# A gated feed-forward kernel: one down product one tile later, the last tile in two column halves, and a reordered opening

## The chip, the cores and the metric

The kernel runs on one core of one Trainium2 chip. The core has five engines with their own instruction streams: TensorE (PE, whose weight loads the trace shows apart as PEld), VectorE (DVE), ScalarE (ACT), GpSimd (POOL) and SyncE (SP). Here SP issues most transfers, and ScalarE some at the start. The metric is device time in microseconds (us), the median of several runs.

## The reference

Cut to what matters; `x` is [16, 256, 256], the conditioning vector 64 wide, FF = 1024:

```
scale = cond @ norm_w.T + 1.0
ms = mean(x * x, axis=-1)
h = x * (scale[:, None, :] * rsqrt(ms + 1e-6))
u = h @ up_w.T                            # up_w: [2 * FF, 256]
val, gate = split(u, 2, axis=-1)
h = val * gelu(gate)                      # exact gelu
hq = round(h * 127 / max|h| per row) / (127 / max|h|)
wq = weights of down_w rounded to -1, 0, 1, times their mean magnitude
y = hq @ wq.T
return y + x
```

## The kernel before

The 4096 rows of x are 32 tiles of 128 rows. Four tiles, two entries of the batch, make a **body**, and there are eight bodies. Tiles, bodies and halves are counted from 0: "tile 0 of the first body" is the kernel's first tile, and in calls such as `down_product(i, j, ...)` or `result(i, j)` i is the body and j the tile in it.

For each tile PE forms `u` in two halves of 512 columns, each a gate part and a val part: `gate_half(i, j, c)`, `val_half(i, j, c)`. Operands are split in a high and a low part, so every part is six matmuls of 512 columns (two chunks of the contraction, three products). ScalarE takes the gelu of the gate part out of PSUM, VectorE multiplies it with the val part into `h` (`h_product`) and takes the row maximum (`h_max`, together `h_half`); `row_factors` makes the quantising factor. ScalarE rounds the row (`h_round`) and turns it into integers (`h_int`). VectorE transposes these in blocks of 32 (`turn_blocks`, one STREAM_TRANSPOSE), SP writes them to DRAM and gathers them back as rows of `h_q` (`store_blocks`, `gather_blocks`). Then PE forms the down product of that tile: eight matmuls of 256 columns (`down_product`), and VectorE adds it to x (`result`), after which SP stores the row.

There is no scheduler. Every engine's order is written out by hand, and engines wait for semaphores that others count up. The first, second and last bodies have orders of their own; the bodies between them run in a loop.

The places that the change touches:

- **The opening.** `COND_FIRST` splits cond and the norm weights in two loads. PE multiplies their first part in `scale_product(0)`, the second in `scale_product(1)`. Ahead of the first it runs matmuls on zeros (`warm_up`: five of 512 columns and `WARM_SHORT` of 128), behind it one of 512 and two of 128. The first 512 columns of the up weights come in three pieces by ScalarE's queue, the first half of the columns of x for the body too; all else by SP's queue. ScalarE loads its function table behind its transfers' issues.
- **The second body.** PE does the down products of the first body between its own halves: of tile 0 in tile 1, of tile 1 in tile 2, of tile 2 in tile 3, each ahead of the last val half. `y_of(0, j)` is `y_ps[j % 2]`, so tiles 0 and 2 share a PSUM bank; the product of tile 2 is called with `results` = 1, that is, `pe.wait_ge(y_done, 1)`: it waits until the result of tile 0 has been read out.
- **The last tile.** It does without the trip through DRAM: PE transposes the rounded rows itself, in two halves, and its down product (L599) is eight matmuls of 256 columns into `val_ps[1]`. VectorE forms the result, and SP stores 128 rows of 256 columns and waits for all stores.

```
            if results is not None:
                pe.wait_ge(y_done, results)
```

Of the kernel before, what the change touches and what calls it, by code (L numbers as in the profile page):

```python
# [21 lines left out]
ALU = mybir.AluOpType  # L22
# [12 lines left out]
WARM_LONG, WARM_SHORT, WARM_LAST = 5, 1, 2  # L35
# [4 lines left out]
def gated_ffn(nc, x_rows, x_cols, cond_norm_t, up_t, down_t, out_rows):  # L40
    bodies, _, K, body_tokens = x_cols.shape
    batches, _, per_batch, D = x_rows.shape
    C = cond_norm_t.shape[0]
    UP_BLOCKS, BLOCK = up_t.shape[1], up_t.shape[3]
    HALVES = UP_BLOCKS // 2
# [7 lines left out]
    with ExitStack() as ctx:  # L53
# [199 lines left out]
        ends_y = [y_ps[0], y_ps[1], val_ps[0], val_ps[1]]  # L253

# [7 lines left out]
        def _(sp):  # L262
# [72 lines left out]
            sp.dma_start(cond_norm_sb[:, COND_FIRST[1]], cond_norm_t[:, COND_FIRST[1]]).then_inc(cond_loaded[1], 16)  # L335
# [16 lines left out]
            for place, j in enumerate(END_ORDER):  # L352
                b = batches - ROWS + j // per_batch
                sp.wait_ge(y_done, last_body * TILES + place + 1)
                sp.dma_start(out_rows[b, :, j % per_batch, :], x_sb[:, b, j % per_batch, :]).then_inc(stored, 16)
            sp.wait_ge(stored, 16 * (batches - ROWS + TILES))
# [51 lines left out]
        def _(pe):  # L408
# [125 lines left out]
            def body(i, last, second=False, third=False):  # L534
                for j in range(TILES):
                    if j % per_batch == 0:
                        pe.wait_ge(xs_ready, i * ROWS + j // per_batch)
                    if second and j == 0:
                        pe.wait_ge(down_step, 1)
                    gate_half(i, j, 0)  # L540
                    if not second and not last and j == RUN_TILE:
                        down_run(i - 1, TILES)
                    val_half(i, j, 0)
                    gate_half(i, j, 1)

                    if last and j == TILES - 1:
                        near_transposes()
                    elif second and j >= 1:
                        if j == 1:
                            pe.wait_ge(down_q_ready, 1)  # L550
                            pe.wait_ge(h_ready, HALVES * TILES)
                        down_product(i - 1, j - 1, 1 if j == TILES - 1 else None)
                    elif third and j == 0:
                        down_product(i - 2, TILES - 1, 2)
                    elif last and j == LAST_RUN_TILE:
                        down_run(i - 1, TILES - 1)
                    if last and j == TILES - 1:
                        last_val_half()
                    else:
                        val_half(i, j, 1)  # L560
# [34 lines left out]
            for c in (1, 0):  # L595
                pe.wait_ge(last_h_q_ready[c], 1)
                for n in range(half):
                    f = c * half + n
                    mm = nc.tensor.matmul(y_of(last_body, TILES - 1)[:, 0:D], end_h_q[:, 1, f, :], down_q[:, f, :],  # L599
                                          start=(f == half), stop=(f == half - 1))  # L600
            mm.then_inc(y_ready, 1)

        @block.scalar
        def _(act):
# [98 lines left out]
            for n, (k, columns) in enumerate(FIRST_PIECES):  # L703
                act.dma_start(up_sb[:, 0, k, columns], up_t[:, 0, k, columns]).then_inc(up_first_loaded[n], 16)
# [19 lines left out]
            with act.Fori(2, bodies - 1) as i:  # L724
# [13 lines left out]
                .then_inc(last_h_q_ready[0], 1)  # L738

        @block.vector  # L740
        def _(dve):
# [188 lines left out]
            def second_body():  # L930
# [10 lines left out]
                result(0, 0)  # L941
# [5 lines left out]
                turn_blocks(1, 1, True)  # L947
                result(0, 1)
# [85 lines left out]
            for place, j in enumerate(END_ORDER):  # L1034
                result(last_body, j, last_body * TILES + place)

# [31 lines left out]
```

## Time and profile before

| | |
|---|---|
| median of 3 runs | 216.17 us |
| the three runs | 216.17, 216.48, 215.06 us |
| profiled execution, its own time | 216.51 us |
| its span, first to last instruction | 214.7 us |
| PE busy | 210.9 us (98%) |
| VectorE busy | 178.4 us (83%) |
| ScalarE busy | 143.4 us (67%) |
| chain of waits | PE 98% |

The span is counted from the program's first instruction; the device time of the same execution is 1.8 us longer. PE's busy time comes from pipelined matmuls whose ends are modelled, so two neighbouring matmuls overlap in the rows, and the distance from one start to the next is what a matmul costs in a stream. The profile's slices show the granted clock of TensorE as full all along.

### The profile page before, as it was taken

How to read it: one execution, taken by the hardware profiler on the slowest of the kernel's cores; microseconds unless marked ns; L12 is line 12 of the kernel's file. 1: busy time of each engine (PE TensorE's matmuls, PEld its weight loads, DVE VectorE, ACT ScalarE, POOL GpSimd, SP SyncE). 2: the span in 40 equal slices, each digit the busy share in tenths (PEclk: the TensorE clock that was granted, in tenths of full speed). 3: DMA queues.
4: the chain of work that ended last, by engine and by line, in shares of the span. 5: the costliest groups of instructions: out<-in, count | busy, mean ns of one | idle time of the engine just before them, and what ended most of it. 6: DMA issues, size and time to landing. Idle time of an engine off the chain costs nothing.

```text
span 214.7 us, 4160 instructions
## 1 busy us (share of the span) xinstructions
PE 210.9 (98%) x1069; PEld 173.3 (81%) x1069; DVE 178.4 (83%) x392; ACT 143.4 (67%) x204; POOL 24.0 (11%) x122
## 2 busy tenths in 40 slices
PE   8999999999999999999999999999999999999994
PEld 4888888788788888888888888888888888888884
DVE  2489989999898948989599777979779895998884
ACT  4269798998657966369575694667753696745631
POOL 1000221001300050001400023000410005000000
PEclk9999999999999999999999999999999999999999
DMA  5992002876478532964439624695229653254565
GB/s 152 334 416 87 5 0 76 275 166 124 98 257 183 150 87 61 259 156 126 97 98 236 151 104 97 225 202 151 67 41 280 157 147 86 72 86 129 176 108 179
DMA packets 75069, 31.69 MB, mean 148 GB/s; under 512 B 64560, under 2 KB 65712, under 8 KB 74928
## 3 DMA queue, kind: packets, MB, share of 16 engines
q1 hardware_dynamic: 74480, 30.88, 53.5%
q10 hardware_dynamic: 576, 0.66, 0.9%
q8 instruction: 5, 0.08, 0.1%
q14 instruction: 8, 0.07, 0.1%
HBM read 19.47 MB, written 12.06 MB: 147 GB/s over the span
## 4 chain that ended last, share of the span: by engine, by line
PE 98%; DVE 0%; POOL 0%; issue 0%; POOLq 0%
PE gate_ps L486 34%; PE val_ps L486 34%; PE y_ps L513 7%; PE gate_ps L431 3%; PE y_ps L431 3%; PE val_ps L431 3%; PE spare_ps L513 2%; PE setup_ps L513 2%; PE setup_ps L486 2%; PE setup_ps L431 2%; PE y_ps L418 1%; PE spare_ps L486 1%; PE spare_ps L431 1%; PE val_ps L599 0%; PE val_ps L584 0%; PE spare_ps L423 0%
## 5 line engine op out<-in xcount | busy, mean ns | idle before, releaser
L617 ACT ACTIVATE gelu<-gate_ps,rs 128x512 f32<-128x512 f32 x58 | 38.8, 675 | 32.9 <-PE gate_ps L486 29.6
L819 DVE TENSOR_TENSOR h<-val_ps,gelu 128x512 f32<-128x512 f32 x57 | 38.7, 680 | 18.0 <-PE val_ps L486 13.1
L626 ACT ACTIVATE h_round<-h,round_bias,quant 128x1024 f32<-128x1024 f32 x28 | 34.9, 1246 | 20.3 <-DVE quant L872 20.2
L486 PE MATMUL val_ps<-up_hi,xs_hi 128*128 128x512 f32 (+1 forms) x108 | 42.7, 395 | 0.0
L486 PE MATMUL gate_ps<-up_hi,xs_hi 128*128 128x512 f32 x108 | 42.0, 389 | 0.0
L486 PE MATMUL gate_ps<-up_lo,xs_hi 128*128 128x512 f32 x108 | 42.0, 389 | 0.0
L486 PE MATMUL gate_ps<-up_hi,xs_lo 128*128 128x512 f32 x108 | 42.0, 389 | 0.0
L486 PE MATMUL val_ps<-up_hi,xs_lo 128*128 128x512 f32 (+1 forms) x108 | 41.9, 388 | 0.0
L486 PE MATMUL val_ps<-up_lo,xs_hi 128*128 128x512 f32 (+1 forms) x108 | 41.9, 388 | 0.0
L636 ACT ACTIVATE h_int<-h_round 128x1024 bf16<-128x1024 f32 x30 | 40.9, 1364 | 0.9
L886 DVE STREAM_TRANSPOSE h_blocks<-h_int 128x512 int32<-128x512 int32 x30 | 33.4, 1112 | 1.3 <-ACT h_int L636 0.9
L486 PEld LDWEIGHTS gate_ps<-up_hi,xs_hi 128*128 128x128 f32 x108 | 20.3, 188 | 4.3
L486 PEld LDWEIGHTS gate_ps<-up_lo,xs_hi 128*128 128x128 f32 x108 | 20.3, 188 | 4.3
L486 PEld LDWEIGHTS gate_ps<-up_hi,xs_lo 128*128 128x128 f32 x108 | 20.3, 188 | 4.2
L486 PEld LDWEIGHTS val_ps<-up_hi,xs_lo 128*128 128x128 f32 x108 | 20.3, 188 | 4.2
L486 PEld LDWEIGHTS val_ps<-up_hi,xs_hi 128*128 128x128 f32 x108 | 20.3, 188 | 3.9
L486 PEld LDWEIGHTS val_ps<-up_lo,xs_hi 128*128 128x128 f32 x108 | 20.3, 188 | 3.9
L830 DVE TENSOR_REDUCE h<-h 128x1 f32<-128x512 f32 x30 | 20.6, 686 | 1.0
L834 DVE TENSOR_REDUCE absmax<-h 128x1 f32<-128x513 f32 x29 | 19.9, 688 | 1.0
L513 PE MATMUL y_ps<-down_q,h_q 128*128 128x256 bf16 x144 | 17.8, 273 | 0.0
L513 PEld LDWEIGHTS y_ps<-down_q,h_q 128*128 128x128 bf16 x144 | 13.3, 98 | 4.2 <-issue 2.8
L365 POOL TENSOR_SCALAR ms<-sumsq 128x4 f32<-128x4 f32 x7 | 1.4, 193 | 124.3 <-ACT square L608 124.3
(148 smaller groups left out, 253.7 us busy)
## 6 DMA issues: line engine op xcount, KB each, us to landing
block_rows<-h_blocks SPq DMA_DIRECT2D x30, 256.0 KB, 2.1
h_q<-block_rows SPq DMA_DIRECT2D x120, 64.0 KB, 2.6
x_sb<-x_rows SPq DMA_DIRECT2D x8, 512.0 KB, 3.8
xt_sb<-x_cols SPq DMA_DIRECT2D x7, 512.0 KB, 4.6
y_rows<-x_sb SPq DMA_DIRECT2D x14, 256.0 KB, 2.3
up_sb<-up_t SPq DMA_DIRECT2D x3, 512.0 KB, 9.1
down_sb<-down_t SPq DMA_DIRECT2D x1, 1024.0 KB, 11.4
y_rows<-x_sb SPq DMA_DIRECT2D x4, 128.0 KB, 1.8
```

Source lines behind the costliest of these rows:

```text
L365: nc.gpsimd.tensor_scalar(v, sumsq[:, tiles], 1.0 / D, EPS, ALU.mult, ALU.add).then_inc(ms_ready, 1)
L418: nc.tensor.matmul(y_ps[0][:, 0:columns], warm[:, 0:P], warm[:, 0:columns], start=True, stop=True)
L431: mm = nc.tensor.matmul(out[:, columns], x_parts[:, j // per_batch, k, tokens], up_part[:, n, k, columns], start=start, stop=stop)
L486: mm = nc.tensor.matmul(out[:, 0:columns.stop - columns.start], x_part, up_part[:, n, k, columns], start=(m == 0), stop=(m == len(every) - 1))
L513: mm = nc.tensor.matmul(y_of(i, j)[:, 0:D], rows[:, n // QUADS, n % QUADS, :], down_q[:, n, :], start=(n == 0), stop=(n == FCH - 1))
L617: nc.scalar.activation(gelu[:, gelu_slot(i, j, c), :], pair(i, j, c)[0][:, :], ACT.Gelu, scale=rs[:, j:j + 1]).then_inc(gelu_ready, 1)
L626: nc.scalar.activation(h_round[:, slot, :], h_of(i, j)[:, 0:FF], ACT.Identity, scale=quant[:, j:j + 1], bias=bias[:, :])\
L636: nc.scalar.activation(h_int[:, slot, :].rearrange("p (f e) -> p e f", e=HALVES), h_round[:, slot, :].rearrange("p (e f) -> p e f", e=HALV ...
L819: nc.vector.tensor_tensor(rows[:, columns], pair(i, j, c)[1][:, :], gelu[:, gelu_slot(i, j, c), :], ALU.mult)\
L830: nc.vector.tensor_reduce(rows[:, FF:FF + 1], rows[:, columns], AX.X, ALU.max, apply_absolute_value=True).then_inc(absmax_ready, 1)
L834: nc.vector.tensor_reduce(absmax[:, :], rows[:, BLOCK:FF + 1], AX.X, ALU.max, apply_absolute_value=True).then_inc(absmax_ready, 1)
L886: nc.vector.transpose(h_blocks[:, slot, :].bitcast(I32).rearrange("p (r g c) -> p g r c", r=QUADS, g=QUADS), h_int[:, slot, :].bitcast(I32 ...
```

## The change

Five edits, all in hand-written orders:

1. `WARM_SHORT` goes from 1 to 3.
2. The second load of cond and norm weights moves from SP's queue, where it stood third, to ScalarE's, between the second and third pieces of the up weights.
3. In the second body the down product of tile 0 moves from tile 1 to tile 2, right ahead of that of tile 1. VectorE's result of tile 0 moves from behind the row factors of tile 1 to behind the block transposition of tile 1, right ahead of the result of tile 1.
4. The last tile's down product is done in two halves of 128 columns, into two PSUM banks (`val_ps[1]`, `spare_ps`), each of eight matmuls; ahead of it stands a wait for the result that used `spare_ps` last. VectorE forms the result of each half by itself.
5. The store of the first half is issued by ScalarE, that of the second by SP.

```diff
-WARM_LONG, WARM_SHORT, WARM_LAST = 5, 1, 2
+WARM_LONG, WARM_SHORT, WARM_LAST = 5, 3, 2
...
+        last_y = [val_ps[1], spare_ps]
+        LAST_COLUMNS = [slice(0, D // 2), slice(D // 2, D)]
...
-            sp.dma_start(cond_norm_sb[:, COND_FIRST[1]], cond_norm_t[:, COND_FIRST[1]]).then_inc(cond_loaded[1], 16)
             sp.dma_start(xt_sb[:, 0, 1, :], x_cols[0, :, 1, :]).then_inc(xt_loaded, 16)
...
-                sp.wait_ge(y_done, last_body * TILES + place + 1)
-                sp.dma_start(out_rows[b, :, j % per_batch, :], x_sb[:, b, j % per_batch, :]).then_inc(stored, 16)
-            sp.wait_ge(stored, 16 * (batches - ROWS + TILES))
+                columns = LAST_COLUMNS[1] if j == TILES - 1 else slice(0, D)
+                sp.wait_ge(y_done, last_body * TILES + place + 1 + (j == TILES - 1))
+                sp.dma_start(out_rows[b, :, j % per_batch, columns], x_sb[:, b, j % per_batch, columns])\
+                    .then_inc(stored, 16)
+            sp.wait_ge(stored, 16 * (batches - ROWS + TILES + 1))
...
-                    elif second and j >= 1:
-                        if j == 1:
-                            pe.wait_ge(down_q_ready, 1)
-                            pe.wait_ge(h_ready, HALVES * TILES)
-                        down_product(i - 1, j - 1, 1 if j == TILES - 1 else None)
+                    elif second and j == 2:
+                        pe.wait_ge(down_q_ready, 1)
+                        pe.wait_ge(h_ready, HALVES * TILES)
+                        down_product(i - 1, 0, None)
+                        down_product(i - 1, 1, None)
+                    elif second and j == TILES - 1:
+                        down_product(i - 1, 2, 1)
...
+            pe.wait_ge(y_done, last_body * TILES)
+            for out, columns in zip(last_y, LAST_COLUMNS):
+                for c in (1, 0):
+                    pe.wait_ge(last_h_q_ready[c], 1)
+                    for n in range(half):
+                        f = c * half + n
+                        mm = nc.tensor.matmul(out[:, 0:D // 2], end_h_q[:, 1, f, :], down_q[:, f, columns],
+                                              start=(f == half), stop=(f == half - 1))
+                mm.then_inc(y_ready, 1)
...
+                if k == 1:
+                    act.dma_start(cond_norm_sb[:, COND_FIRST[1]], cond_norm_t[:, COND_FIRST[1]])\
+                        .then_inc(cond_loaded[1], 16)
                 act.dma_start(up_sb[:, 0, k, columns], up_t[:, 0, k, columns]).then_inc(up_first_loaded[n], 16)
...
+            act.wait_ge(y_done, bodies * TILES)
+            act.dma_start(out_rows[batches - 1, :, per_batch - 1, LAST_COLUMNS[0]],
+                          x_sb[:, batches - 1, per_batch - 1, LAST_COLUMNS[0]]).then_inc(stored, 16)
...
                 row_factors(1, 1)
-                result(0, 0)
                 h_half(1, 2, 0)
                 scaled_parts(2, 0, True)
                 turn_blocks(1, 0, True)
                 h_half(1, 2, 1)
                 row_factors(1, 2)
                 turn_blocks(1, 1, True)
+                result(0, 0)
                 result(0, 1)
...
-            for place, j in enumerate(END_ORDER):
+            for place, j in enumerate(END_ORDER[:-1]):
                 result(last_body, j, last_body * TILES + place)
+            for n, (out, columns) in enumerate(zip(last_y, LAST_COLUMNS)):
+                row = x_sb[:, batches - 1, per_batch - 1, columns]
+                dve.wait_ge(y_ready, bodies * TILES + n)
+                nc.vector.scalar_tensor_tensor(row, out[:, 0:D // 2], end_dequant[:, TILES - 1:TILES], row,
+                                               ALU.mult, ALU.add).then_inc(y_done, 1)
```

VectorE's order in the second body, before, from the row factor of tile 1 (L872) on; L898 is a result, L886 a block transposition, L819 and L830 or L834 an h half:

```order
L872 SCALAR_TENSOR_TENSOR quant<-rs,inverse 128x1
L898 SCALAR_TENSOR_TENSOR x_sb<-y_ps,end_dequant,x_sb 128x256
L819 TENSOR_TENSOR h<-val_ps,gelu 128x512
L830 TENSOR_REDUCE h<-h 128x1
L753 TENSOR_SCALAR xs_hi<-xt_sb,scale_sb 128x256 x2
L758 SCALAR_TENSOR_TENSOR xs_lo<-xt_sb,scale_sb,xs_hi 128x256 x2
L886 STREAM_TRANSPOSE h_blocks<-h_int 128x4x4x32
L819 TENSOR_TENSOR h<-spare_ps,gelu 128x512
```

And the piece where the change puts that result, VectorE in the changed kernel (its lines are 14 further on), from the row factor of tile 2 on:

```order
L886 SCALAR_TENSOR_TENSOR quant<-rs,inverse 128x1
L900 STREAM_TRANSPOSE h_blocks<-h_int 128x4x4x32
L912 SCALAR_TENSOR_TENSOR x_sb<-y_ps,end_dequant,x_sb 128x256 x2
L833 TENSOR_TENSOR h<-val_ps,gelu 128x512
L844 TENSOR_REDUCE h<-h 128x1
```

The result of tile 0 no longer stands behind the row factor of tile 1; it is the first of the two behind the transposition.

PE in tile 3 of the second body, in the changed kernel, with the waits in brackets; before, the row of the down product is the same (as L513):

```order
L489 MATMUL gate_ps<-up_lo,xs_hi 128x512
L489 MATMUL gate_ps<-up_hi,xs_lo 128x512
L516 MATMUL y_ps<-down_q,h_q 128x256 [waits y_done,turned2]
L516 MATMUL y_ps<-down_q,h_q 128x256 x7
L489 MATMUL val_ps<-up_hi,xs_hi 128x512 [waits h_ready]
```

The wait for `y_done`, which counts results, stands here before and after; the result that it waits for has moved.

ScalarE's opening in the changed kernel:

```order
L709 DMA xt_sb<-x_cols 128x256
L714 DMA up_sb<-up_t 128x256 x2
L712 DMA cond_norm_sb<-cond_norm_t 64x128
L714 DMA up_sb<-up_t 128x512
L716 ACT_TABLE_LOAD
L716 ACTIVATE gelu<-round_bias 128x1
```

One issue more stands ahead of the third piece of up, the table load and all of ScalarE's work.

## Rows read from the trace of the kernel before

**Rows 1.** The page's head: busy time, share of the span and instructions.

```profile
span 214.7 us, 4160 instructions
PE 210.9 (98%) x1069; PEld 173.3 (81%) x1069; DVE 178.4 (83%) x392; ACT 143.4 (67%) x204; POOL 24.0 (11%) x122
```

**Rows 2.** Waits of PE: who waited for whom, us in total, times, longest.

```profile
PE spare_ps L564 <- POOL unit L389: 1.1, 1, 1.1
```

**Rows 3.** Timeline of PE's down products: start, us, instruction, idle time before.

```profile
39.56 0.78 PEld L513 LDWEIGHTS y_ps<-down_q,h_q 128*128 128x128 bf16 x8 [0.42 <-issue]
...
52.31 0.77 PEld L513 LDWEIGHTS y_ps<-down_q,h_q 128*128 128x128 bf16 x8 [0.26 <-issue]
52.31 1.05 PE L513 MATMUL y_ps<-down_q,h_q 128*128 128x256 bf16 x8
```

**Rows 4.** Timeline of VectorE in the second body.

```profile
46.53 0.16 DVE L872 SCALAR_TENSOR_TENSOR quant<-rs,inverse 128x1 f32<-128x1 f32 x1
46.62 0.48 DVE L898 SCALAR_TENSOR_TENSOR x_sb<-y_ps,end_dequant,x_sb 128x256 f32<-128x256 f32 x1
47.02 0.68 DVE L819 TENSOR_TENSOR h<-val_ps,gelu 128x512 f32<-128x512 f32 x1
...
52.61 1.13 DVE L886 STREAM_TRANSPOSE h_blocks<-h_int 128x512 int32<-128x512 int32 x1
53.67 0.44 DVE L898 SCALAR_TENSOR_TENSOR x_sb<-y_ps,end_dequant,x_sb 128x256 f32<-128x256 f32 x1
```

**Rows 5.** Timeline of ScalarE there.

```profile
46.16 0.65 ACT L617 ACTIVATE gelu<-gate_ps,rs 128x512 f32<-128x512 f32 x1
```

**Rows 6.** Timeline of PE in the opening, and one piece of the chain.

```profile
3.63 0.60 PE L423 MATMUL spare_ps<-cond_norm_sb 64*128 64x16 f32 x2
4.75 0.78 PE L431 MATMUL gate_ps<-up_hi,xs_hi 128*128 128x256 f32 x2
5.33 0.69 PE L431 MATMUL gate_ps<-up_hi,xs_lo 128*128 128x256 f32 x2
9.21 0.63 PE L431 MATMUL setup_ps<-up_lo,xs_hi 128*128 128x512 f32 x1
9.63 0.62 PE L431 MATMUL y_ps<-up_lo,xs_hi 128*128 128x512 f32 x1
13.47 2.72 PE val_ps L431 x12
```

**Rows 7.** Timeline of SP's, ScalarE's and VectorE's opening.

```profile
2.01 0.49 SPq L335 DMA_DIRECT2D cond_norm_sb<-cond_norm_t  x1
2.54 0.59 SPq L336 DMA_DIRECT2D xt_sb<-x_cols  x1
1.17 1.42 ACTq L704 DMA_DIRECT2D up_sb<-up_t  x3
4.03 0.40 ACT L709 ACTIVATE up_hi<-up_sb 128x256 fp32r<-128x256 f32 x1
8.85 0.36 DVE L767 TENSOR_SCALAR xs_hi<-xt_sb,y_ps 128x256 fp32r<-128x256 f32 x1 [2.21 <-DMA xt_sb<-x_cols]
```

**Rows 8.** Timeline of the last tile; transfers: KB each, us from issue to landing.

```profile
209.66 0.61 PE L591 MATMUL gate_ps<-ident,h_round 128*128 128x128 f16 x8
L591 PE MATMUL gate_ps<-ident,h_round x8: 219/219/219, 209.7 to 210.1; 128*128 128x128 f16 x8
210.98 1.04 PE L599 MATMUL val_ps<-down_q,end_h_q 128*128 128x256 bf16 x8
211.15 0.89 PE val_ps L599 x8
212.06 0.48 DVE L898 SCALAR_TENSOR_TENSOR x_sb<-val_ps,end_dequant,x_sb 128x256 f32<-128x256 f32 x1 [0.37 <-PE val_ps L599]
y_rows<-x_sb SPq DMA_DIRECT2D x14, 256.0 KB, 2.3
y_rows<-x_sb SPq DMA_DIRECT2D x4, 128.0 KB, 1.8
up_sb<-up_t ACTq DMA_DIRECT2D x2, 128.0 KB, 2.9
```

**Rows 9.** Timeline of VectorE where it last waits for PE before the second body.

```profile
27.23 0.16 DVE L999 TENSOR_SCALAR down_mean<-gate_ps 128x1 f32<-128x1 f32 x1 [0.62 <-PE gate_ps L479]
```

More of the change, by code:

```diff
@@ L594, in _ @@
             down_product(last_body, 1, None)
[L595 to L601, printed above, removed]
+            pe.wait_ge(y_done, last_body * TILES)
[7 more added lines that the diff above has]
+                mm.then_inc(y_ready, 1)
         @block.scalar
```

## The prediction, made before the changed kernel was run

> **What bounds the kernel now.** I read the page's head first: PE is busy for 210.9 of the 214.7 us [rows 1]. The waits of PE come next, and their only row is the 1.1 us of the start [rows 2]. So nothing that another engine does costs time here unless it makes PE wait, and every wait that PE is given between its first matmul and its last moves the end by its own length. The question for each edit is therefore what PE waits for at that place. The timelines answer that: of PE at its down products [rows 3], of VectorE and ScalarE in the second body [rows 4, 5], of all queues in the first 13 us [rows 6, 7], and of the last tile [rows 8]. The sum is made against the profiled execution, 216.51 us with a span of 214.7 us; the median of the three runs is 216.17, that is 0.34 lower.
>
> **The down product of tile 0, one tile further on.** PE's work does not change: eight matmuls stand in tile 2 in place of tile 1. In tile 1 their first weight load had 0.42 us of idle time ahead of it where the same load of tile 3 had 0.26 [rows 3], so some 0.16 us of wait for the gathered rows may go.
>
> What decides is VectorE. The product of tile 2 of the first body (issued in tile 3 of the second) writes the same bank as that of tile 0 and waits until the result of tile 0 has been read (`down_product(i - 1, 2, 1)` waits for y_done at 1). Before, that result ran at 46.62 us, 5.7 us ahead of the product's start at 52.31 [rows 3, 4], and the wait cost nothing. The change puts the result behind `turn_blocks(1, 1)`, just ahead of the result of tile 1. Before, that transposition began at 52.61 and the next result at 53.67 [rows 4]: both later than 52.31, when PE wants to go on.
>
> How early can VectorE be there? It gives up a result between 46.62 and 47.02, 0.40 us of its time. But what follows, the product h of tile 2, needs a gelu that ScalarE ran from 46.16 for 0.65 us [rows 5], so till 46.81; with a hand-over of 0.05 us VectorE starts at 46.86 and gains 0.16. From there the timeline has no idle time till 53.67. So the result of tile 0 starts at 53.67 - 0.16 = 53.51, takes 0.44 to 0.48 us [rows 4], ends near 53.97, and PE starts near 54.01 instead of 52.31: **a new wait of 1.70 us**. The 0.16 us saved in tile 1 are swallowed by it, since PE then only comes earlier to a later gate. Queued behind the waiting product are all of PE's later matmuls, and VectorE and ScalarE, which wait for those; nothing that PE had to spare is left to take it up [rows 2]. Bounds: 1.46 us (the whole 0.40 gained, and 0.06 less of hand-over) to 1.90 us.
>
> **The first 13 us.** Two matmuls of 128 columns more stand ahead of the first scale product, a quarter each of the 0.42 us that 512 columns take there [rows 6], 0.21 us together. They lie in PE's wait for the load of cond, which ended at 3.63 [rows 6]: at most 0.05 us on the path. The second load of cond leaves SP's queue, where its issue ran from 2.01 to 2.54, and so the load of x's second half, and all loads behind it, are issued 0.53 us earlier [rows 7]. It enters ScalarE's queue behind two issues of up, each 1.42/3 = 0.47 us [rows 7]. That pushes back the third of up, the table load, and the first up_hi from 4.03 to 4.50, ready at 4.90 instead of 4.43. PE's first products began at 4.75 and the next pair only at 5.33, 0.58 us on, where a pair at this speed takes two of 256 columns, 0.42 us [rows 6]: of the 0.2 us that PE starts later, 0.15 are covered. With the matmuls above: **+0.05 us**, bounds 0 and 0.3.
>
> PE ran those 13 us slowly. The granted clock reads 1.00 throughout, but 512 columns took 0.42 us from 9.21 to 9.63 and 2.72/12 = 0.227 us after 13.47 [rows 6]: the lower level, 1.2 GHz, then 2.4 GHz. Before it rose, PE had been at work from its warm-up on, with an idle patch up to 3.63 us and two slender products there. If the change closes that patch enough for an earlier rise, PE gets ahead. What that is worth is capped by VectorE, since the new wait is for VectorE: it last waited for PE at 27.23 us, for 0.62 us [rows 9], and before that for the load of x's second half at 8.85 us, after 2.21 us of idle time [rows 7]. With PE ahead it can come 0.62 us sooner, and with the load ahead by its 0.53 us of issue, 1.15 us together. Without an earlier rise PE is not ahead, VectorE waits for it at 27.23 all the same, and the earlier load is worth nothing. Ends 0 and -1.15 us; I take **-0.20 us**, near the upper end, since the scale product and ScalarE's later up_hi still leave PE patches of idle time before 5 us.
>
> **The last tile.** Eight matmuls of 256 columns, 1.04 us from the first start to the end [rows 8], become sixteen of 128 columns, with sixteen weight loads. The nearest row is the eight transposes of 128 columns, 0.61 us in all of which each one's own length is 0.22, so 0.39/7 = 0.056 us from one to the next [rows 8]; sixteen end after 15 x 0.056 + 0.22 = 1.06 us, as late as now. The result of the second half is 128 columns wide: between the 0.16 us of a row of one column [rows 4] and the 0.48 us of 256 [rows 8], about the middle, 0.32, saves 0.16 us. The store carries 64 KB: 256 KB land in 2.3 us and 128 KB in 1.8 [rows 8], so 64 KB in 1.55 to 1.8; I take 0.09 us of it. The first half's store leaves by ScalarE's queue some 0.45 us before the other and is covered, unless it lands as slowly as that queue's 2.9 us at the start [rows 8]. **-0.25 us**; bounds -0.41, and +0.65 where weight loads don't overlap as the transposes' do: sixteen at the 0.77/8 = 0.096 us of the down products [rows 3] take 1.54 us in place of 0.89, and of that 0.65 nothing is hidden.
>
> The Trainium skill (TensorE: Matmul & The Clock Gate, section Back-to-back issue gap) speaks against this edit: it gives about 81 ns per matmul of 128 columns in a stream of pairs of load and matmul. By it the sixteen would take an estimated 1.30 us and the time would come out at 217.9 us; the transposes' 56 ns [rows 8] do not agree with it, but their fixed operand is another one.
>
> **Sum:** +1.70 + 0.05 - 0.20 - 0.25 = +1.30 us, 217.8 against the profiled execution; 0.34 less for the median: **217.5 us**, 0.6% above 216.17.
>
> **The rivals.**
> 1. *The opening gives back most of it* (0.20). The clock rises sooner and VectorE comes the full 1.15 us ahead. For it: 0.62 and 2.21 us of idle time there [rows 7, 9]. Against it: PE's patches before 5 us do not all go. 217.5 - 0.95 = 216.6 us.
> 2. *Not slower* (0.08). The load of x's second half lands 1.2 us sooner, as it gets clear of other loads, and PE is 1.8 us ahead as well; then VectorE is 1.8 us ahead at 27 us and finds PE only just waiting. It decides from 1.5 us on. 217.5 - 1.6 = 215.9 us. For it: of the 2.21 us of idle time 1.2 would be needed. Against it: the issue moves by 0.53 only [rows 7].
> 3. *The halves are bound by their weight loads* (0.12): the 0.65 us above in place of none, 217.5 + 0.65 = 218.2 us. For it: 0.096 us a load in the down products [rows 3]; against it: the transposes [rows 8]. This is the mechanism that the page named above has with a smaller price.
> 4. *The new wait lowers PE's clock* (0.05). If eight matmuls of 512 columns behind it run at 0.42 instead of 0.227 us [rows 6], 1.6 us come on top: 219.1 us. Against it: the patch at 3.6 us is the only one in these rows, and it was before the clock had risen.
>
> **Numbers.** The forecast case has 0.55. The range 216.2 to 218.6 takes in it, rival 1 and rival 3 with the bounds of the terms, and leaves out rivals 2 and 4 and tails, some 0.17. One per cent (2.2 us) is about what a measurement of this kernel tells from no change. Faster by that needs 214.0 or less, beyond all that the opening and the end can give: 0.02. Slower needs over 218.3: rival 4 and a third of rival 3, 0.09. Within: 0.89.
>
> **What would show it.** Right: PE idle for 1.4 to 1.9 us ahead of the down product in tile 3 of the second body, put down to VectorE's result, with that result right behind a transposition, started near 53.5 us, or sooner by what the opening gained; PE without another wait behind it; the sixteen products within 1.1 us. Wrong: no such idle time (then VectorE came sooner, rivals 1 and 2); 512 columns at 0.23 us before 9 us (the opening); loads some 0.1 us apart at the end (rival 3); 0.42 us for 512 columns after 54 us (rival 4).

## The result, and the profile after

The changed kernel takes **219.26 us** (median of 6 runs, 218.32 to 220.48) beside 216.33 us for the kernel before on the same chip: a ratio of **1.0158, 95% interval 1.0126 to 1.0190**. A repeat gave 1.0162 (1.0127 to 1.0197). Forecast were 217.5 us and at most 218.6: the sign was right, the loss is more than twice the forecast one. The profiled execution took 220.48 us, so it is one of the long ones; its span is 218.7 us, 4.0 more than in [rows 1].

Page of the changed kernel: span, then busy time of each engine, its share of the span and its instructions.

```profile
span 218.7 us, 4182 instructions
PE 212.9 (97%) x1079; PEld 175.1 (80%) x1079; DVE 178.9 (82%) x393; ACT 143.3 (66%) x204; POOL 23.8 (11%) x122
```

PE is busy for 2.0 us more than before, though the change gives it hardly any more work: it worked at the lower clock for longer. The other 2 us are waits. The waits of PE, us in total, times, longest:

```profile
PE y_ps L516 <- DVE x_sb L912: 1.9, 1, 1.9
PE spare_ps L569 <- POOL unit L392: 1.1, 1, 1.1
PE y_ps L426 <- DMA cond_norm_sb<-cond_norm_t: 0.2, 1, 0.2
```

The second row is the only one there was before [rows 2]. The first is the forecast wait for the result of tile 0 (L516 is the down product now, L912 the result). The third is new and was not forecast: the second scale product (L426) waits for its load.

**The wait in the second body.** Timelines of VectorE and of PE there (start, us, instruction, idle time before it and what ended it):

```profile
48.77 0.16 DVE L886 SCALAR_TENSOR_TENSOR quant<-rs,inverse 128x1 f32<-128x1 f32 x1
49.13 0.69 DVE L833 TENSOR_TENSOR h<-val_ps,gelu 128x512 f32<-128x512 f32 x1 [0.20 <-ACT gelu L624]
...
54.73 1.11 DVE L900 STREAM_TRANSPOSE h_blocks<-h_int 128x512 int32<-128x512 int32 x1
55.76 0.84 DVE L912 SCALAR_TENSOR_TENSOR x_sb<-y_ps,end_dequant,x_sb 128x256 f32<-128x256 f32 x2
```

```profile
56.35 1.03 PE L516 MATMUL y_ps<-down_q,h_q 128*128 128x256 bf16 x8 [1.86 <-DVE x_sb L912]
...
57.46 0.39 PE L489 MATMUL val_ps<-up_lo,xs_hi 128*128 128x512 f32 x1
57.69 0.40 PE L489 MATMUL val_ps<-up_hi,xs_lo 128*128 128x512 f32 x1
```

The two results now stand together behind the transposition at 54.73, and PE starts 0.15 us after the first of them, near 56.20 (at 0.44 us for one, [rows 4]), is done. The same places before are [rows 4] and [rows 3]. Behind the wait 512 columns follow each other at 0.23 us.

**The opening.** Timeline of PE, before and then in the changed kernel:

```profile
7.65 0.61 PE L423 MATMUL y_ps<-cond_norm_sb 64*128 64x16 f32 x2
...
10.06 0.42 PE L431 MATMUL setup_ps<-up_hi,xs_lo 128*128 128x512 f32 x1
10.32 0.40 PE L431 MATMUL y_ps<-up_hi,xs_lo 128*128 128x512 f32 x1
...
13.30 0.39 PE L431 MATMUL val_ps<-up_hi,xs_hi 128*128 128x512 f32 x1
```

```profile
5.28 0.76 PE L434 MATMUL gate_ps<-up_hi,xs_hi 128*128 128x256 f32 x2
...
8.33 0.61 PE L426 MATMUL y_ps<-cond_norm_sb 64*128 64x16 f32 x2 [0.15 <-DMA cond_norm_sb<-cond_norm_t]
...
10.31 0.63 PE L434 MATMUL y_ps<-up_lo,xs_hi 128*128 128x512 f32 x1
10.74 0.63 PE L434 MATMUL setup_ps<-up_hi,xs_lo 128*128 128x512 f32 x1
...
14.41 0.40 PE L434 MATMUL y_ps<-up_hi,xs_hi 128*128 128x512 f32 x1
14.64 0.39 PE L434 MATMUL setup_ps<-up_lo,xs_hi 128*128 128x512 f32 x1
...
15.56 0.39 PE L434 MATMUL val_ps<-up_hi,xs_hi 128*128 128x512 f32 x1
```

The first product starts at 5.28 instead of 4.75 [rows 6], and 512 columns take 0.43 us (10.31 to 10.74) until about 14.2, then 0.23; before, the step came near 10.1. The first val product starts at 15.56; before it was at 13.30. The loss by then is 2.26 us: 0.53 by the first product, 0.68 by the second scale product (8.33 beside 7.65), and the other 1.6 behind it, where no wait is listed and PE runs at the lower clock for longer. The loads, from the lists of transfers (KB, us from issue to landing), first of the kernel before, then of the changed one:

```profile
cond_norm_sb<-cond_norm_t SPq DMA_DIRECT2D x1, 32.0 KB, 3.9
up_sb<-up_t ACTq DMA_DIRECT2D x1, 256.0 KB, 5.2
```

```profile
cond_norm_sb<-cond_norm_t ACTq DMA_DIRECT2D x1, 32.0 KB, 6.1
up_sb<-up_t ACTq DMA_DIRECT2D x1, 256.0 KB, 7.4
```

Issued at 2.01 on SP's queue [rows 7], the second load of cond landed at 5.9 us, and PE needed it at 7.65. Issued at 2.15 on ScalarE's it lands at 8.25. The third piece of up, behind it, comes later too. Timeline of ScalarE, one line of before and two of the changed kernel:

```profile
7.41 0.63 ACT L709 ACTIVATE up_hi<-up_sb 128x512 fp32r<-128x512 f32 x1 [1.29 <-DMA up_sb<-up_t]
```

```profile
4.73 0.40 ACT L719 ACTIVATE up_hi<-up_sb 128x256 fp32r<-128x256 f32 x1
10.17 0.63 ACT L719 ACTIVATE up_hi<-up_sb 128x512 fp32r<-128x512 f32 x1 [3.85 <-DMA up_sb<-up_t]
```

The third up_hi starts 2.8 us later. The first one starts at 4.73 instead of 4.03 [rows 7], as one more issue stands ahead of it; PE's first product needs it (in e16 below 0.30 us of idle time ahead of that product, at 5.29, are put down to ScalarE's up_hi), and that is where the first 0.53 us come from.

**The last tile.** Timelines of PE and VectorE, then the stores of the halves:

```profile
213.69 0.61 PE L596 MATMUL gate_ps<-ident,h_round 128*128 128x128 f16 x8
215.01 0.61 PE L606 MATMUL val_ps<-down_q,end_h_q 128*128 128x128 bf16 x8
215.45 0.61 PE L606 MATMUL spare_ps<-down_q,end_h_q 128*128 128x128 bf16 x8
```

```profile
215.66 0.35 DVE L1053 SCALAR_TENSOR_TENSOR x_sb<-val_ps,end_dequant,x_sb 128x128 f32<-128x128 f32 x1
216.10 0.35 DVE L1053 SCALAR_TENSOR_TENSOR x_sb<-spare_ps,end_dequant,x_sb 128x128 f32<-128x128 f32 x1
```

```profile
y_rows<-x_sb ACTq DMA_DIRECT2D x1, 64.0 KB, 2.0
y_rows<-x_sb SPq DMA_DIRECT2D x1, 64.0 KB, 1.8
```

Eight products of 128 columns take 0.44 us (215.01 to 215.45), 0.055 each. From the transposes to the end of the last result there are 2.76 us (213.69 to 216.45), before 2.88 (209.66 to 212.54, [rows 8]). But 64 KB land in 1.8 us, just as 128 KB did, and what follows the last result takes 2.25 us instead of 2.16.

### The profile page after: what moved, and what is told of

It reads as the page before. It is cut to its first block, busy times and chain, and to the rows that moved or that the text cites. A ratio compares the mean times of both kernels' runs of the same rounds, so it can differ in the third digit from the quotient of the medians.

```text
span 218.7 us, 4182 instructions
## 1 busy us (share of the span) xinstructions
PE 212.9 (97%) x1079; PEld 175.1 (80%) x1079; DVE 178.9 (82%) x393; ACT 143.3 (66%) x204; POOL 23.8 (11%) x122
## 4 chain that ended last, share of the span: by engine, by line
PE 92%; DMA 3%; DVE 2%; issue 1%; ACTq 1%; DVEq 0%
PE val_ps L489 33%; PE gate_ps L489 32%; PE y_ps L516 7%; PE y_ps L434 3%; DMA cond_norm_sb<-cond_norm_t 3%; PE val_ps L434 2%; PE gate_ps L434 2%; PE spare_ps L516 2%; PE setup_ps L516 2%; PE setup_ps L434 2%; PE setup_ps L489 2%; PE spare_ps L489 1%; PE spare_ps L434 1%; ACTq L714 0%; PE val_ps L589 0%
## 5 line engine op out<-in xcount | busy, mean ns | idle before, releaser
L516 PE MATMUL y_ps<-down_q,h_q 128*128 128x256 bf16 x144 | 17.6, 273 | 1.9 <-DVE x_sb L912 1.9
L516 PEld LDWEIGHTS y_ps<-down_q,h_q 128*128 128x128 bf16 x144 | 13.3, 98 | 5.8 <-issue 4.3
```

What stands on the lines that cost most here:

```text
L516: mm = nc.tensor.matmul(y_of(i, j)[:, 0:D], rows[:, n // QUADS, n % QUADS, :], down_q[:, n, :], start=(n == 0), stop=(n == FCH - 1))
```

## The experiments

Two theories at the start. **First: the wait costs its 1.9 us, and the rest of the loss is the second load of cond,** late on ScalarE's queue. **Second: something else costs the rest:** the third piece of up behind that load, or the halves, or the warm-up. Later a question was added: how much of the load's cost is a clock that rises late. Unless said otherwise a diff is against the kernel before, and ratios are to it, with 95% intervals.

### Each part alone

**e1_down_only:** the down product and its result, as in the diff of the change. 

> Of the five edits only the third: the down product of tile 0 one tile later, and VectorE's result of tile 0 behind the second block transposition. Theory (the new wait costs its full length wherever PE stands): PE idle 1.7 to 1.9 us ahead of the down product in tile 3 of the second body, time 1.7 to 1.9 us over before. Rival (the loss is made in the opening, and the wait only takes up time that PE had to give because VectorE was late from the opening on): the same wait is under 0.5 us here and the time within 0.5 us of before.

Measured: 217.90 us, **1.0103** (1.0066 to 1.0140). PE in its trace:

```profile
52.40 1.03 PE L513 MATMUL y_ps<-down_q,h_q 128*128 128x256 bf16 x8 [1.92 <-DVE x_sb L900]
```

The wait is the same 1.9 us, although everything here runs 4 us earlier than in the changed kernel. So it does not depend on the opening: where PE is ahead VectorE is ahead by as much (the first result starts 40.3 us behind the first val product in e1, 40.2 in the changed kernel).

**e2_cond_only:** the load alone moved.

```
-            sp.dma_start(cond_norm_sb[:, COND_FIRST[1]], ...)
 ...
+                if k == 1:
+                    act.dma_start(cond_norm_sb[:, COND_FIRST[1]], ...)
```

> Of the five edits only the move of cond's second load from SP's queue to ScalarE's, ahead of the third piece of up. Theory (on ScalarE's queue that load and the third piece of up land late, and PE's opening waits or runs on slowly): cond lands some 6 us after its issue, the third piece of up after 9.5 us, PE starts the val products (13.30 us before) 1 to 2.3 us later, and the time is 0.8 to 2.3 us over before. Rival (the move is harmless, the profile of the changed kernel only met a late rise of the clock): the loads land late but the time is within 0.4 us of before.

Measured: 216.88 us, **1.0057** (1.0026 to 1.0088). Seven of eleven runs lie at 216.4 to 217.0, four at 218.4 to 218.8. In the profiled one, 218.83, cond takes 6.3 us to land and the third piece 7.5, and the step to 0.23 us per 512 columns comes near 13.9 us.

**e3_warm_only:** `WARM_SHORT` 3 instead of 1. 

> Of the five edits only the two short warm-up matmuls more. Theory (they lie in the wait for cond's first load and do not change when the clock rises): within 0.3 us of before. Rival (the closed idle patch lets the clock rise sooner): 512 columns take 0.23 us before 8 us and the time is 0.4 to 0.7 us below before. Second rival (they delay the first scale product): 0.1 to 0.3 us over before.

Measured: 215.42 us, 0.9981 (0.9958 to 1.0005); the step comes near 6 us. In e1, with the old warm-up, it comes by 5.2 us, so an early step is not shown to be the warm-up's work, and its gain of 0.4 us is not clear of noise.

**e4_tail_only:** the halves of the last tile alone. 

> Of the five edits only the last tile in two column halves with two stores. Theory (the matmuls take what they took, the last result 0.13 us less, the store the same fixed time): 0.1 to 0.2 us below before. Rival (the half store saves time as well): 0.25 to 0.4 us below. Second rival (something in the end waits): at or above before.

Measured: 215.57 us, 1.0001 (0.9971 to 1.0031).

The four ratios multiply to 1.0142; the whole gave 1.0158. The halves and the warm-up are no visible part of the loss.

### Each costly part taken back

**e5_result_early:** the changed kernel with the result of tile 0 right behind the first half of h of tile 2:

```
                 h_half(1, 2, 0)
+                result(0, 0)
                 scaled_parts(2, 0, True)
 ...
-                result(0, 0)
                 result(0, 1)
```

> All five edits, but VectorE's result of tile 0 stands behind the h half of tile 2 (two transpositions' worth earlier), so that PE finds it done in tile 3. Theory (the wait costs its length): no idle time of PE ahead of that down product and 1.8 to 2.2 us less than the changed kernel, so about 1 us over before. Rival (the wait hides another one, for the gathered rows of tile 2 or a PSUM bank): PE waits there or soon behind for something else, and under 0.7 us comes back.

Measured: 216.80 us, **1.0074** (1.0046 to 1.0102): 1.8 us back, and PE has no wait for a result.

**e6_cond_back:** the changed kernel with the load back on SP's queue. 

> All five edits but the cond load, which stands in SP's queue as before. Theory (the load's move costs about 1.2 us by itself and adds to the wait): 1.5 to 2.2 us over before, PE idle 1.9 us ahead of the down product of tile 3 all the same. Rival (with an early opening the wait grows by as much as the opening gains, since VectorE does not come along): 3 us over before, the wait 3 us long.

Measured: 217.40 us, **1.0079** (1.0051 to 1.0107): 1.7 us back; the wait of 1.9 us stays. Its profiled execution, at 219.14 the longest of nine, shows something else. Timeline of PE behind the wait, then the busy time in two stretches, in and behind it (PE, PEld, DVE, ACT, POOL, each with its instructions; granted clock; share of DMA; GB/s):

```profile
53.41 1.61 PE L517 MATMUL y_ps<-down_q,h_q 128*128 128x256 bf16 x8 [1.92 <-DVE x_sb L910]
...
55.26 0.63 PE L490 MATMUL val_ps<-up_lo,xs_hi 128*128 128x512 f32 x1
55.68 0.63 PE L490 MATMUL val_ps<-up_hi,xs_lo 128*128 128x512 f32 x1
...
57.27 0.39 PE L490 MATMUL gate_ps<-up_hi,xs_hi 128*128 128x512 f32 x1
```

```profile
50.00:53.40 3.40, 1.49 (x7) 0.93 (x6) 3.26 (x8) 2.82 (x7) 1.23 (x7) 1.00 0.68 147
53.40:58.00 4.60, 4.58 (x18) 3.65 (x19) 2.07 (x4) 1.67 (x2) 1.74 (x9) 0.63 0.53 120
```

Here the clock fell, not in the wait but some 0.3 us behind it: in shorter stretches the granted clock reads 1.00 up to 53.6 us, 0.50 (the lower level, 1.2 GHz) from 53.8 to 57.0 and 1.00 from 57.2 on (0.63 is the mean of the whole stretch), and 512 columns take 0.42 us until 57. From the product's start to the first gate product behind it there are 3.86 us (53.41 to 57.27), in the changed kernel 2.27 (56.35 to 58.62): 1.6 us on top of the wait. That is rival 4 with its price. It is not the rule: a mean granted clock of 0.992, which such a stretch gives, stands in two of the nine runs, and in none of the first six runs of the changed kernel (0.999 to 1.000). It also stands in one run of e7 below (218.54 us), which has no such wait and was not profiled; that the wait makes the clock fall is not shown.

### What about the load costs time

**e7_cond_last:** the load on ScalarE's queue, but behind the third piece. 

> The kernel before, with cond's second load on ScalarE's queue behind the third piece of up instead of ahead of it. First theory (SP's loads, issued 0.5 us sooner, take the bandwidth from ScalarE's queue): the third piece of up lands after 9 us although it is issued as before, cond after 8 us, and the time is 0.5 to 1.5 us over before. Second theory (the third piece was late because it stood behind cond in its own queue): it lands by 7.7 us, and only cond is late; the time is 0 to 0.5 us over before.

Measured: 218.71 us, **1.0122** (1.0076 to 1.0169). The third piece is nearly on time (5.4 us to landing), cond again takes 6.2 us and lands 0.8 us after PE wants it:

```profile
PE y_ps L422 <- DMA cond_norm_sb<-cond_norm_t: 0.8, 1, 0.8
```

The landings are those of the second theory; the loss of 2.6 us is above what either expected, and the step comes near 14.0 us. So the load costs time without a late third piece. It still has its issue ahead of ScalarE's work (PE's first product starts at 5.14), and these two are not parted here. Its 6 us do not depend on its place among the pieces: 6.3 us ahead of the third piece in e2, 6.2 behind it.

**e8_swap_only:** the load left on SP's queue, one place later, behind the second half of x. 

> The kernel before, with cond's second load one place later in SP's own queue, behind the load of x's second half; ScalarE's queue is as before. Theory (x's second half gets its 0.5 us and more, and nothing on ScalarE's queue is late): x's second half lands by 8 us, cond by 7 us, the time 0 to 0.5 us below before. Rival (x's second half is not what the opening waits for): no difference. Second rival (the third piece of up is late here too, so that any sooner load on SP's queue costs): 0.5 to 1 us over before.

Measured: 217.03 us, 1.0056 (1.0015 to 1.0098), runs from 214.58 to 218.85, three of them above 218.3; without those three the means differ by 0.25%. The profiled one was the shortest (cond 4.5 us, step by 5.4 us). No long one was profiled: inconclusive.

**e13_cond_filled** is e2 with PE's gap filled, **e14_fill_only** the kernel before with the same fill:

```
                     if k == 1:
+                        warm_up(2, BLOCK)
                         scale_product(1)
```

> The move of cond's second load alone, with two more warm-up products of 512 columns (0.86 us of PE at 0.43 us each) ahead of the second scale product, where PE was idle. First theory (the late load costs time because it leaves PE idle there, and the clock then rises only near 14 us): 512 columns at 0.23 us from 5 to 8 us on, 215.2 to 216.2 us, at most 1.002 of before. Second theory (the late data cost by themselves, the patch is no cause of the late rise): 512 columns at 0.43 us until near 13 us as without the fill, 1.006 or more. A third (the rise varies by itself from execution to execution): two groups of times, near 215 and near 218 us.

> The kernel before with the same two products ahead of the second scale product, and nothing else. First theory (an idle patch there delays the rise of the clock, also in the kernel before, where it came near 10 us in the profiled execution): rise by 8 us, 0.997 to 1.000 of before. Second theory: the fill takes 0.4 to 0.9 us of PE and gives nothing, 1.002 to 1.004.

Measured: e13 217.01 us, **1.0045** (1.0026 to 1.0064), all eight runs within 216.78 to 217.12; e14 216.52 us, 0.9997 (0.9971 to 1.0022). PE in e13:

```profile
7.99 0.96 PE L417 MATMUL y_ps<-warm 128*128 128x512 bf16 x2
8.88 0.39 PE L422 MATMUL y_ps<-cond_norm_sb 64*128 64x16 f32 x2
...
9.54 0.39 PE L430 MATMUL y_ps<-up_hi,xs_hi 128*128 128x512 f32 x1
9.77 0.39 PE L430 MATMUL setup_ps<-up_lo,xs_hi 128*128 128x512 f32 x1
```

The step comes by 8.9 us instead of 13.9, and the upper group of e2 is gone: that much of the first theory held. But the time stays 0.45% above before, against an expected 0.2% at most. Between e13 and e14, at like clocks, the first val product starts at 13.75 and 13.30 us; the fill takes up the wait for cond, and of the 0.45 us 0.33 are there by the gate product that needs the third piece (10.91 and 10.58).

**e16_cond_again** (e2 once more), **e17_after_again** (the changed kernel once more) and **e15_after_filled** (the changed kernel with the fill) were to show the same in the whole change.

> The whole change with two more warm-up products of 512 columns ahead of the second scale product. First theory (an idle patch there lets the clock rise late in some executions; the load itself costs the rest): the 512 columns at 0.23 us from about 9 us on, as with the fill in the move alone (8.8 us); one narrow group of times, 217.8 to 218.6 us, 1.009 to 1.012 of before, and the new wait is still 1.9 us. Second theory (the patch has nothing to do with the rise): two groups as in the whole change, 218.3 to 218.8 and 219.7 to 220.5.

> The whole change unaltered, for another profile of it and more times. If an execution of the lower group (218.3 to 218.8 us) is profiled, the first theory expects its 512 columns at 0.23 us from 8 to 11 us on, the second load of cond as late as in the other (6.1 us to landing) and the wait of 1.9 us in both. The second theory expects no difference in the opening.

> The move of cond's second load alone, one more look. In an execution of the lower group (216.4 to 217.0 us) the first theory expects 512 columns at 0.23 us from 8 to 11 us on and cond as late as before (6.0 to 6.3 us to landing); in one of the upper group (218.4 to 218.8) near 13 us again.

Measured: e15 218.79 us, 1.0137 (1.0114 to 1.0159), runs of 218.35 to 219.31, step near 10.7 us; e17 219.51 us, 1.0162, its profile (220.05 us) with the step near 12.7; e16, a single run, 218.44 us, step near 13. The fill takes away the longest runs, but gives less than expected, some 0.2%, with intervals that overlap; its step came later than the 9 us expected. The wait for the result is 1.8 us in e15, and 1.2 in e17 where PE had lost 0.4 us already, to the gathered rows of tile 1. Both second profiles fell on long executions, so no short one of either kernel was profiled. One profile stands in for it: e5 has the load on ScalarE's queue, e4 has it on SP's, and in both the step comes in the second scale product. Timelines of PE, of e4 and then of e5:

```profile
9.82 0.62 PE L435 MATMUL gate_ps<-up_hi,xs_hi 128*128 128x512 f32 x2
...
12.54 0.39 PE L435 MATMUL val_ps<-up_hi,xs_hi 128*128 128x512 f32 x1
```

```profile
8.35 0.55 PE L426 MATMUL y_ps<-cond_norm_sb 64*128 64x16 f32 x2 [0.18 <-DMA cond_norm_sb<-cond_norm_t]
...
10.90 0.70 PE L434 MATMUL gate_ps<-up_hi,xs_hi 128*128 128x512 f32 x2 [0.40 <-ACT up_hi L719]
...
13.75 0.39 PE L434 MATMUL val_ps<-up_hi,xs_hi 128*128 128x512 f32 x1
```

With the step at the same place of the work the moved load costs 1.2 us by the first val product. The scale product starts 0.5 us later (7.87 in e4): 0.3 of that are there at PE's first product (5.28 and 4.97), which waits for ScalarE, and 0.2 are the wait for cond. Another 0.6 come by the gate product, which waits for the late third piece.

### The sum of it, and a version that beats both

Each span can be cut at the first val product: the opening ends there, and the rest of the program follows.

| kernel (one execution each) | opening, us | rest, us |
|---|---|---|
| before | 13.30 | 201.4 |
| changed; again; with fill | 15.56; 14.93; 14.27 | 203.1; 203.4; 203.2 |
| e1 down product alone | 11.53 | 203.3 |
| e2 load alone; again; with fill | 15.48; 15.06; 13.75 | 201.5; 201.5; 201.4 |
| e3 warm-up alone | 11.56 | 201.8 |
| e4 last tile alone | 12.54 | 201.3 |
| e5 result early | 13.75 | 201.2 |
| e6 load back | 12.55 | 204.8 |
| e7 load last; e8 load later on SP | 15.73; 11.55 | 201.6; 201.3 |
| e9; e12 (below) | 12.47; 12.73 | 201.2; 201.1 |
| e14 fill alone | 13.30 | 201.2 |

The rest is 201.1 to 201.8 us without the wait and 203.1 to 203.4 with it; e6 has the fallen clock besides. The opening is 13.75 us or more in all six unfilled profiles with the load on ScalarE's queue, and 13.30 or less in all eight without.

**e12_mended:** the changed kernel with both mended (the diff of e5, and the load back on SP's queue). **e9_warm_down_early:** the same with the last tile as before.

> The whole change with its two costly places mended: the second load of cond stays on SP's queue, and the result of tile 0 is made right behind the first half of h of tile 2. Theory (the wait and the moved load are the whole loss, and they add up): 1.0158 less 0.0084 less 0.0079 leaves 0.9995, 215.0 to 216.2 us beside 215.8 for the kernel before; PE has no wait for a result in tile 3 of the second body, and 512 columns take 0.23 us from about 6 to 8 us on. Rival (something else in the change costs time too, or the two losses overlap): 216.8 us or more.

> As the kernel with both places mended, but with the last tile as it was before: more warm-up and the moved down product alone, with its result in time. Theory: the halves of the last tile are worth nothing either way, so this is the same as the mended kernel within 0.3%, 0.997 to 1.000 of before. Rival: the halves gain the 0.25 us that the prediction gave them, so this is 0.1% slower than the mended kernel, which an interval of 0.3% cannot show; only the end of the profile can.

Measured: e12 215.18 us, **0.9959** (0.9938 to 0.9979), beside 216.24 for the kernel before; e9 215.32 us, 0.9974 (0.9955 to 0.9994). PE's one wait in e12 beside that of the start, and VectorE's result where it stands now:

```profile
PE gate_ps L435 <- DVE xs_hi L779: 0.7, 1, 0.7
```

```profile
47.70 0.47 DVE L910 SCALAR_TENSOR_TENSOR x_sb<-y_ps,end_dequant,x_sb 128x256 f32<-128x256 f32 x1
```

The mended version is faster than both kernels, by 1.1 us than the one before. It got back 2.0%, the two taken apart 1.6%; the 0.4% between them is within their intervals together. In none of its twelve runs is the granted clock under 0.999. Why it is faster than the kernel before is not shown: the warm-up alone (e3) gave 0.9981, with an interval that reaches 0.9958. Its 0.7 us of wait in the opening is for VectorE, which there waits until 9.07 us for the load of x's second half. From e12 to e9 the rest of the span differs by 0.16 us for the halves; the times cannot tell that apart.

## Why the prediction was wrong

- **What bounds the kernel:** held in the second body, where the wait moved the end and nothing that VectorE or ScalarE had to spare took it up. It did not hold in the opening: the working looked for waits of PE, and there 2.26 us were lost with 0.2 us of new wait in the list; 1.6 of them are the lower clock's.
- **The wait, +1.70 us:** the mechanism, the place and the order on VectorE were as forecast; the wait is 1.9 us in the traces, at the upper bound. Counted from the first val product the down product starts 1.8 us later than before (56.35 - 15.56 beside 52.31 - 13.30), 1.9 in e1. The hand-over from the result to PE takes 0.15 us where the working took 0.04, and VectorE gained 0.13 instead of 0.16; with these two put in, 1.70 becomes 1.84. In time the part costs 2.2 us (1.4 to 3.0).
- **The opening, +0.05 and -0.20 us:** this step failed. Load and warm-up cost 1.2 - 0.4 = 0.8 us by e2 and e3, and 1.7 us when the load is taken back in e6. Two terms failed. The working priced the *issue* of the moved load too low: it put ScalarE's first up_hi back by 0.47 us and took most of that as covered, net +0.05; it came 0.70 us later (4.73), and PE's first two pairs of products 0.53 and 0.51 us later (5.28 and 5.84), nothing covered. And it never priced the *landing*, neither of that load nor of the third piece behind it: that cond would land in 3.9 us there too was taken without a word, and so the second scale product, for which it is loaded, was not asked about. It lands 2.3 us later. That used up the 1.75 us which the load had to spare, and PE waits where it had not. The two short matmuls, priced at 0.05 us at most, put the first scale product back by 0.14 us in e3 (3.77 beside 3.63). The earlier load of x's second half, for which the gain was booked, was worth nothing in this profile: VectorE now waits for the scale product instead, as the idle time ahead of its xs_hi shows.

```profile
8.98 0.36 DVE L781 TENSOR_SCALAR xs_hi<-xt_sb,y_ps 128x256 fp32r<-128x256 f32 x1 [2.14 <-PE y_ps L426]
```

- **The clock in the opening:** the working saw that it could rise sooner and named the patches that speak against it, but left out the other direction, a later rise: its bounds were 0 and -1.15. The profiles of e2 and of the changed kernel, two of each, show the rise at 12.7 to 14.2 us, against 10.1 before.
- **The cap by VectorE** on what an earlier rise is worth (0.62 and 0.53 us) was wrong as well. With an opening of 11.53 us in e1 VectorE was as far ahead as PE, and the wait stayed 1.9 us.
- **The last tile, -0.25 us:** the sixteen products end as forecast (1.05 us from 215.01 to the second bank's end near 216.06), the result saves 0.13 us (forecast 0.16), the smaller store saves nothing (forecast 0.09). In the spans 0.03 to 0.16 us remain, in the times 0.0 with 0.6 either way.
- **The rivals:** 1 and 2 rested on an opening that gains; it lost. 3 fell: the loads overlap at 0.055 us. The Trainium skill's figure for that case (TensorE: Matmul & The Clock Gate, section Back-to-back issue gap: about 81 ns for 128 columns) does not agree with the 55 ns here; the measurement decides. 4 is not what the changed kernel's profiles show, but it is real: in e6 1.6 us come on top, the price that the rival has (its own working, eight times 0.193, gives 1.54).
- **The range** missed because the opening's bounds ended at +0.3 us. With +0.8 (e2 and e3) or +1.7 (e6) in place of -0.15 and 1.9 in place of 1.70, the sum is 218.7 or 219.6 us, on either side of the 219.26 measured.

What stays open: why the moment at which the clock rises differs between executions of the same kernel, how much of the load's cost in the times is that clock, and why the load lands later on ScalarE's queue. What stands ahead of it there does not explain it by its size: 384 KB, while in e8 on SP's queue 420 KB stood ahead and it landed in 4.5 us. The Trainium skill (DMA: Bandwidth & Descriptors, section Issuing engines are not separate DMA queues) says that transfers of all issuing engines run on the same 16 DMA engines and that issuing from several saves only issue time. Taken as a price, that would make the load land an estimated 0.14 us later, with its issue; this does not agree with what was measured, and the measurement decides: the same 32 KB took 3.9 to 4.6 us on SP's queue and 5.9 to 6.3 on ScalarE's, in every profile.

## What to carry to other kernels

A load that changes its queue is priced by when it lands there, against the time its first reader needs it; the nearest rows are those of the transfers that the new queue already carries, not its own on the old one. Here those rows, 2.9 and 5.2 us (in [rows 8] and in the list for the opening), would still have been short of the 6.1 measured, so such a term needs a bound above them. And an issue on an engine that also computes puts back all of that engine's later work. An instruction that frees a buffer is moved no later than the next writer's due time, and here one line, the result right behind the next h, makes the whole wait go. In the first microseconds, before the clock has risen, a term for it needs both signs.

## What was not expected of the hardware

- In the opening the granted clock reads 1.00 while 512 columns take 0.43 us; in e6 behind the wait it reads 0.50 for the same 0.42 us. The spacing of matmuls is the safer sign of the level.
- The rise to 0.23 us per 512 columns came anywhere from some 5 us (e1, e8, e9) to 14.2 us (the changed kernel), and it differs between executions of one kernel.
- A wait of 1.8 to 1.9 us between busy stretches was followed, some 0.3 us after PE went on, by the lower clock for some 3.4 us in one profiled execution (e6) and not in three others (the changed kernel, e1, e15).
- Half the bytes did not make the last store land sooner: 1.8 us for 64 KB as for 128 KB.
